# Attention beside a mixture of experts: PSUM banks divided anew between VectorE's and ScalarE's tiles

### What is the reference?

```python
# x is 8 x 512 x 128
xn = layernorm(x)
q, k, v = xn @ Wq, xn @ Wk, xn @ Wv              # 16 query heads and 8 key heads of 8
a_dot = softmax(q4 @ k4.T / sqrt(8)) @ v4        # per batch and head, 512 x 512
a_mem = (elu(q) @ memory) / (elu(q) @ memory_norm)
s = a_dot * (1 - w) + a_mem * w
# mixture: top 2 of 8 experts for each token
h1 = gelu(xn @ w1[e].T + b1[e])                  # 512 hidden
m  = sum over the two experts of gate * (h1 @ w2[e].T + b2[e])
out = x + s * silu(m)
```

### What does the change do?

Turned maxima, turned outputs, turned rows and results move to bank 6, one tile at a time. VectorE's ring of two pairs keeps the maxima and the hidden layer. ScalarE's tiles take banks 4 and 5 as one pair, read by one exponential of 1024 columns; the next scores wait until it is done. The copy of the turned rows moves from ScalarE to VectorE. `o_tmp` gets three buffers. The second half of the expert weights is loaded up to some slots earlier. The last part (sum of the two expert rows, tanh, silu, product, final sum) is done for one batch in each slot from slot 236 on instead of every second slot from 236 on, its second reload four slots after the first instead of eight, and GpSimd's final sums stand in the slots instead of behind the loop.

```diff
-RELOAD, FINAL = 230, 240
+RELOAD, FINAL = 230, 238
...
     for n in range(BLOCKS):
-        t = MOE_FIRST + MOE_STEP * n + 2
+        t = MOE_FIRST + MOE_STEP * n - 1
         if k == t + (6 - t) % 8:
...
-            for j in range(2):
-                scalar["exp", 2 * k + j] = len(scalar)
+            scalar["exp", k] = len(scalar)
...
-            vector["turned maxima", u] = len(vector)
+            small["turned maxima", u] = len(small)
...
-            vector["output", u] = len(vector)
+            small["output", u] = len(small)
...
-            scalar["rows", n] = len(scalar)
+            small["rows", n] = len(small)
...
-            vector["result", *nq] = len(vector)
+            small["result", *nq] = len(small)
...
-        o_tmp = sb("o_tmp", [P, TPB, 4, DH])
+        o_tmp = sb("o_tmp", [P, 3, TPB, 4, DH])
...
+            def last_sum(b):
+
+                r = slice(b * TPB, (b + 1) * TPB)
+                pool.wait_ge(f_prod, b + 1)
+                pool.tensor_tensor(att[:, r, :], att[:, r, :], xs[:, r, :], ALU.add).then_inc(fin_ready, 1)
+
             def slot(k):
+                b = k - 3 - FINAL
+                if 0 <= b < BATCH - 1:
+                    last_sum(b)
...
-                if FINAL <= k + 4 and (k - FINAL) % 2 == 0 and (k + 4 - FINAL) // 2 < BATCH:
-                    b = (k + 4 - FINAL) // 2
+                b = k + 2 - FINAL
+                if 0 <= b < BATCH:
...
-                    for t in (2 * k, 2 * k + 1):
-                        act.wait_ge(scalar_full, SCALAR["exp", t] + 1)
-                        if t % 4 == 0 and c >= 2:
-                            act.wait_ge(pv_psum, c - 1)
-                        A.activation(probs[:, t % 8, :], ps[:, scalar_bank("exp", t), :], ACT.Exp, scale=SCALE)\
-                         .then_inc(scalar_free, 1)
+                    c, j = k // 2, 2 * (k % 2)
+                    act.wait_ge(scalar_full, SCALAR["exp", k] + 1)
+                    if k % 2 == 0 and c >= 2:
+                        act.wait_ge(pv_psum, c - 1)
+                    A.activation(probs[:, 4 * (c % 2) + j:4 * (c % 2) + j + 2, :], ps[:, 4:6, :], ACT.Exp, scale=SCALE)\
+                     .then_inc(scalar_free, 1)
...
+                n = block_at(k, 0)
+                if n is not None:
+                    dve.wait_ge(small_full, SMALL["rows", n] + 1)
+                    V.tensor_copy(x_cols[:], ps[:, 6, :]).then_inc(small_free, 1)
...
-            def free_scalar(*item):
-
-                if SCALAR[item] >= 3:
-                    pe.wait_ge(scalar_free, SCALAR[item] - 2)
+            def free_small(*item):
+
+                if SMALL[item] >= 1:
+                    pe.wait_ge(small_free, SMALL[item])
...
-                    free_scalar("exp", 2 * k + 1)
+                    if k >= 1:
+                        pe.wait_ge(scalar_free, SCALAR["exp", k - 1] + 1)
```

More of the change, by code:

```diff
@@ L175, in readers @@
 def readers():
-    vector, scalar = {}, {}
+    vector, small, scalar = {}, {}, {}
     for k in range(-LEAD, LAST):
@@ L198, in readers @@
         if nq is not None:
-            vector["result", *nq] = len(vector)
-    return vector, scalar
-VECTOR, SCALAR = readers()
+            small["result", *nq] = len(small)
+    return vector, small, scalar
+VECTOR, SMALL, SCALAR = readers()
 def vector_bank(*item):
     return 2 * (VECTOR[item] % 2)
-def scalar_bank(*item):
-    return 4 + SCALAR[item] % 3
 def build(nc, x, wq, wk, wv_router, mem_block, mem_weight, w_experts, b1_experts, b2_experts, consts_in, out):
@@ L344, in build @@
         vector_full, vector_free = sem("vector_full"), sem("vector_free")
+        small_full, small_free = sem("small_full"), sem("small_free")
         scalar_full, scalar_free = sem("scalar_full"), sem("scalar_free")
@@ L453, in second_part @@
                 if n >= 2:
-                    sp.wait_ge(vector_free, VECTOR["result", n - 2, 3] + 1)
+                    sp.wait_ge(small_free, SMALL["result", n - 2, 3] + 1)
                 for h in range(2):
@@ L463, in maxima_rows @@
             def maxima_rows(u):
-                sp.wait_ge(vector_free, VECTOR["turned maxima", u] + 1)
+                sp.wait_ge(small_free, SMALL["turned maxima", u] + 1)
                 for row, part in ((24, m_hi), (25, m_lo)):
@@ L475, in slot @@
                     if u >= 1:
-                        sp.wait_ge(scalar_full, SCALAR["exp", 16 * u - 1] + 1)
+                        sp.wait_ge(scalar_full, SCALAR["exp", 8 * u - 1] + 1)
                     load_queries(u + 3)
@@ L483, in slot @@
                     sp.wait_ge(k_psum, BATCH)
-                if k in (RELOAD, RELOAD + 8):
-                    for b in range(4 * (k > RELOAD), 4 + 4 * (k > RELOAD)):
+                if k in (RELOAD, RELOAD + 4):
+                    for b in range(k - RELOAD, k - RELOAD + 4):
                         for i, tiles in enumerate((y_first, y_second)):
@@ L567, in result_rows @@
             def result_rows(n):
-                pool.wait_ge(vector_free, VECTOR["result", n, 3] + 1)
+                pool.wait_ge(small_free, SMALL["result", n, 3] + 1)
                 pool.tensor_copy(y_ids[:, n % 2, :], x_rows[:, n % 4, :, TOKEN]).then_inc(y_ids_ready, 1)
@@ L578, in result_rows @@
                                             in_=y_rows[:, q, :], in_offset=None).then_inc(y_stored, 16)
+            def last_sum(b):
+                r = slice(b * TPB, (b + 1) * TPB)
+                pool.wait_ge(f_prod, b + 1)
+                pool.tensor_tensor(att[:, r, :], att[:, r, :], xs[:, r, :], ALU.add).then_inc(fin_ready, 1)
             def slot(k):
+                b = k - 3 - FINAL
+                if 0 <= b < BATCH - 1:
+                    last_sum(b)
                 u = unit_at(k, 9)
                 if u is not None and u < UNITS - 1:
-                    pool.wait_ge(vector_free, VECTOR["output", u] + 1)
+                    pool.wait_ge(small_free, SMALL["output", u] + 1)
                     part = unit_columns(u)
-                    pool.tensor_tensor(part, part, o_tmp[:], ALU.add).then_inc(att_ready, 1)
+                    pool.tensor_tensor(part, part, o_tmp[:, u % 3], ALU.add).then_inc(att_ready, 1)
                     if u % 2 == 1 and has_unit(u + 3):
@@ L600, in _ @@
                 slot(k)
[L602 to L605, removed]
         @block.scalar
@@ L662, in slot @@
                 if has_pair(k):
-                    c = k // 2
-                    for t in (2 * k, 2 * k + 1):
-                        act.wait_ge(scalar_full, SCALAR["exp", t] + 1)
-                        if t % 4 == 0 and c >= 2:
-                            act.wait_ge(pv_psum, c - 1)
-                        A.activation(probs[:, t % 8, :], ps[:, scalar_bank("exp", t), :], ACT.Exp, scale=SCALE)\
-                         .then_inc(scalar_free, 1)
+                    c, j = k // 2, 2 * (k % 2)
[4 more added lines that the diff above has]
+                     .then_inc(scalar_free, 1)
                 u = unit_at(k, 8)
@@ L673, in slot @@
                     if u >= 1:
-                        act.wait_ge(vector_full, VECTOR["output", u - 1] + 1)
+                        act.wait_ge(small_full, SMALL["output", u - 1] + 1)
                     A.copy(pv_sb[:], ps[:, 7, :]).then_inc(pv_copied, 1)
[L676 to L683, removed]
+                b = k - FINAL
+                if 0 <= b < BATCH:
                     r = slice(b * TPB, (b + 1) * TPB)
@@ L818, in slot @@
                 if u is not None:
-                    bank = vector_bank("turned maxima", u)
-                    dve.wait_ge(vector_full, VECTOR["turned maxima", u] + 1)
+                    dve.wait_ge(small_full, SMALL["turned maxima", u] + 1)
                     if u >= 1:
                         dve.wait_ge(m_rows, 32 * u)
-                    V.tensor_copy(m_hi[:], ps[0:16, bank, 0:P]).then_inc(m_hi_ready, 1)
+                    V.tensor_copy(m_hi[:], ps[0:16, 6, 0:P]).then_inc(m_hi_ready, 1)
                     dve.wait_ge(m_hi_ready, u + 1)
-                    V.tensor_tensor(m_lo[:], ps[0:16, bank, 0:P], m_hi[:].bitcast(F32), ALU.subtract).then_inc(vector_free, 1)
+                    V.tensor_tensor(m_lo[:], ps[0:16, 6, 0:P], m_hi[:].bitcast(F32), ALU.subtract).then_inc(small_free, 1)
                 u = unit_at(k, 9)
                 if u is not None:
-                    dve.wait_ge(vector_full, VECTOR["output", u] + 1)
-                    o = ps[:, vector_bank("output", u), :].rearrange("p (t j d) -> p t j d", t=TPB, j=4)
+                    dve.wait_ge(small_full, SMALL["output", u] + 1)
+                    o = ps[:, 6, :].rearrange("p (t j d) -> p t j d", t=TPB, j=4)
                     V.reciprocal(rden[:], o[:, :, :, DH]).then_inc(o_chain, 1)
                     dve.wait_ge(o_chain, u + 1)
[L832 to L835, removed]
+                    if u >= 3:
+                        dve.wait_ge(att_ready, u - 2)
```

(47 more changed lines are left out.)

### What did one profiled run look like?

How to read it: one execution, slowest core, us unless ns; L and a number is a source line. 1 busy time by engine, 2 the same in 40 slices (tenths; PEclk the granted TensorE clock), 3 DMA queues, 4 the chain that set the end, 5 groups by cost and what they waited for, 6 DMA issues and landing times.

```text
span 682.5 us, 10883 instructions
## 1 busy us (share of the span) xinstructions
PE 526.0 (77%) x3444; PEld 265.1 (39%) x3444; DVE 496.3 (73%) x828; ACT 432.0 (63%) x723; POOL 220.2 (32%) x270
## 2 busy tenths in 40 slices
PE   0848557587888888988888889888898888877671
PEld 0814222133444444444444444444444444433220
DVE  5586787677677777777777777777777677757965
ACT  2525406558477767776777677667767676766871
POOL 3417757700123312331233123302321331123544
PEclk9968957989899999999999999999999999979975
DMA  9707644232213423343332234232342433301703
GB/s 269 233 7 229 180 140 111 84 104 69 72 55 112 121 67 98 95 111 98 94 106 86 74 102 127 62 87 64 113 119 68 112 84 91 88 30 46 220 16 108
DMA packets 69798, 70.83 MB, mean 104 GB/s; under 512 B 15984, under 2 KB 49008, under 8 KB 69744
## 3 DMA queue, kind: packets, MB, share of 16 engines
q1 hardware_dynamic: 65136, 60.65, 32.2%
q0 software_dynamic: 4608, 9.51, 4.2%
HBM read 45.85 MB, written 23.74 MB: 102 GB/s over the span
## 4 chain that ended last, share of the span: by engine, by line
PE 50%; DVE 22%; POOL 9%; issue 7%; DMA 4%; SPq 4%; ACT 3%; POOLq 0%; DVEq 0%
PE ps L1030 15%; DVE neg_max L815 15%; PE ps L967 13%; PE ps L1007 10%; POOL x_slots L564 9%; PE ps L1018 9%; DMA b_rows<-in_b_experts 2%; DVE h_f L840 2%; PE ps L908 1%; ACT probs L668 1%; DVE att L870 1%; SPq L426 1%; DMA xs<-in_x 1%; DMA x_slots<-xn,slots 1%; DVE xnT L861 1%
## 5 line engine op out<-in xcount | busy, mean ns | idle before, releaser
L668 ACT ACTIVATE probs<-ps 128x512 f32<-128x512 f32 x512 | 277.8, 595 | 185.5 <-PE ps L974 185.1
L815 DVE TENSOR_REDUCE neg_max<-ps 128x2 f32<-128x1024 f32 x256 | 312.6, 1225 | 61.4 <-PE ps L967 52.4
L967 PE MATMUL ps<-k_rot,q_stack 32*128 32x512 f32 x512 | 133.9, 521 | 53.4 <-DVE neg_max L815 28.2
L1030 PE MATMUL ps<-probs,v_pair 128*32 128x512 f32 x1024 | 143.3, 633 | 1.2 <-ACT probs L668 1.2
L974 PE MATMUL ps<-q_stack,k_rot 32*128 32x512 f32 x512 | 133.2, 515 | 2.1 <-ACT probs L668 2.1
L1018 PE MATMUL ps<-scratch,h_f 128*128 128x128 f32 x640 | 94.3, 292 | 32.7 <-DVE neg_max L815 26.5
L967 PEld LDWEIGHTS ps<-k_rot,q_stack 32*128 32x128 f32 x512 | 50.9, 191 | 176.4 <-issue 96.6
L1018 PEld LDWEIGHTS ps<-scratch,h_f 128*128 128x128 f32 x640 | 79.6, 195 | 54.2 <-DVE neg_max L815 35.9
L585 POOL TENSOR_TENSOR att<-att,o_tmp 128x128 f32<-128x128 f32 x31 | 14.8, 477 | 243.9 <-DVE o_tmp L834 243.8
L576 POOL DMA_INDIRECT y_tokens<-y_rows,y_ids x80 | 78.1, 976 | 33.4 <-issue 18.3
L1007 PE MATMUL ps<-x_cols,scratch 128*128 128x256 f32 x320 | 83.2, 398 | 1.5 <-ACT x_cols L681 0.9
(11 more groups left out here) (101 smaller groups left out, 391.6 us busy)
## 6 DMA issues: line engine op xcount, KB each, us to landing
scratch<-in_w_experts SPq DMA_DIRECT2D x80, 256.0 KB, 2.5
x_slots<-pads SPq DMA_DIRECT2D x20, 260.0 KB, 5.4
x_rows<-x_slots SPq DMA_DIRECT2D x20, 260.0 KB, 3.0
q_stack<-q_rows SPq DMA_DIRECT2D x128, 36.0 KB
q_rows<-q_split SPq DMA_DIRECT2D x16, 256.0 KB
b_rows<-in_b_experts SPq DMA_DIRECT2D x40, 64.0 KB
xs<-in_x SPq DMA_DIRECT2D x8, 256.0 KB, 4.6
k_rows<-k_split SPq DMA_DIRECT2D x16, 128.0 KB
```

The costliest lines, as they stand in the source:

```text
L668: A.activation(probs[:, t % 8, :], ps[:, scalar_bank("exp", t), :], ACT.Exp, scale=SCALE)\
L815: V.tensor_reduce(neg_max[:, u % 2, 4 * j + c:4 * j + c + 5:4], ps[:, bank:bank + 2, :], AX.X, ALU.max, negate=True).then_inc(vector_free, 1)
L967: ins = T.matmul(ps[:, bank + j - j0, :], q_stack[r, u % 4, P * c:P * (c + 1)], k_rot[r, u // 2 % 3, :], start=True, stop=True)
L1030: ins = T.matmul(ps[32 * j:32 * j + 32, 7, :], v_pair[:, u // 2 % 2, c, VW * j:VW * j + 32], probs[:, 4 * (c % 2) + j, :], start=(c == 0), ...
```

### What were the times without the change?

| What | Value |
| --- | --- |
| Time, median of 3 runs | 683.78 us (683.52 to 685.32) |
| The profiled execution: own time, span | 684.34 us, 682.5 us |
| TensorE matmul, busy | 526.0 us, 77% |
| VectorE, busy | 496.3 us, 73% |
| ScalarE, busy | 432.0 us, 63% |
| GpSimd, busy | 220.2 us, 32% |
| Busy in 400 to 500 us: TensorE, VectorE, ScalarE | 86.66, 74.07, 69.69 us |
| Granted clock of TensorE in 400 to 500 us, in 660 to 682.5 us | 0.98, 0.69 |

### What was expected?

Three engines go round together once a slot, TensorE nearest to being the bound; +2.3 us a block, +46 us over 20 blocks, about 8 us outside them, about 6 back at the end: 730 us, between 708 and 750.

### What happened to the run time?

Run time went up by 14.3%.

The changed kernel takes 782.89 us in the median of four runs (778.79 to 786.80); the kernel before took 684.55 us (683.52 to 688.07). The ratio is 1.143, with a 95% interval of 1.135 to 1.150. The change makes the kernel slower by some 98 us.

A forecast was written before the change was run, and what follows sets the result against it.

The forecast's parts named there:

- the clock: TensorE's granted clock: the forecast gave it no term and no cost.
- the end of the kernel: Behind the blocks: final sums done earlier were to give back about 6 us.
- the queue for the one bank: Odd slots with a turned tile: the result waits for VectorE, 0.42 us each, 2.5 times a block, +1.05 us.
- The loop over ScalarE's one pair: Next scores wait for the whole exponential: sums slots lose 0.31 us, four times a block, +1.24 us.
- a slot's floor: Shortest slot in the blocks: 0.58 + 1.03 + 0.14, about 1.75 us; a sums slot took 1.44 us.
- Ahead of the blocks and behind them: Some 40 slots outside the blocks: about 8 us added, about 6 given back at the end.
- The way to the other side: Exponential's loop within 1.45 us, few collisions waiting: about 670 us; faster by over 0.3% had chance 0.06.
- collisions: Small tiles meeting in an odd slot, where one must wait for the bank; few waiting would favour about 670 us.

### Why was the prediction wrong: right in direction, too small?

The forecast was slower, 730 us within 708 to 750; the time is 782.9 us. The direction held, but the forecast loss was about half of the measured one. The step that failed first is that every matmul was counted at the speed it had before: the clock was put at nothing, and it cost some 30 us. Two terms were also mis-sized: the end of the kernel, taken as a gain of 6 us, lost 8, and the queue for the one bank cost 28 us instead of 21. Of the shortfall of some 52 us the clock makes 30, the end 14, the queue 7 and the stretch ahead of slot 32 another 5; smaller terms took back about 4.

**What decided the outcome.** The change gave TensorE two new waits and, mostly through one of them, a lower clock. The first wait, and the dearer, is the queue for the one bank of the small tiles (turned maxima, turned outputs, turned rows, results). In slots 32 to 231, called the blocks here, two small tiles met in one slot 48 times, and there TensorE stood still until VectorE had read the first. With turned maxima, turned outputs and results put back into VectorE's ring, and the rest of the change kept, the kernel took 732.0 us instead of 782.9: the queue, with the lower clock behind it, costs 50.9 us. The second is ScalarE's single pair, whose whole exponential the next scores wait for. Of the 47.6 us that remain (732.0 against 684.5 of before) 23.6 lie in the sums slots of the blocks and are this wait; 8.2 lie ahead of the blocks, where it is the main cause too, and the rest, in the hidden-layer slots and behind the blocks, isn't shown to be its work. The queue belongs to the schedule, not to the bank: with turned maxima and outputs moved into even slots, where but for one slot no other small tile stands, the kernel took 681.6 us, just below before. That gains more than the queue had cost, since the kernel before too paid 2.91 us where a turned tile met a result. Now the result's slot takes 1.75 us, and a turned output adds 0.27 us to a plain sums slot, turned maxima nothing.

**The loop over ScalarE's one pair: right.** The forecast built a slot's floor of 1.75 us from 0.58 us to the exponential, an estimated 1.03 for it and 0.14 back, and charged 0.31 us for each slot with weighted sums. Measured: 1.75 us, with the exponential at 1.02. With matmuls that nobody reads put into the waits for the bank, so that the clock stayed up, the 78 sums slots of the blocks cost 23.7 us more than before (137.3 against 113.6); the forecast had 24.8.

**The queue for one bank: right in kind, too small.** The forecast charged 0.42 us for each of 50 meetings, 21 us. With the clock kept up by the added matmuls, a turned tile with a result costs 3.40 instead of 2.91 us, close to that. But nine of the 48 slots hold a turned tile and gathered rows, and these went from 1.82 to 2.96 us, 1.1 and not 0.42: rows used to lie in ScalarE's ring and never queued with a turned tile. Together 28.1 us (161.5 against 133.4).

**The clock: the term that was missing.** In the changed kernel TensorE waits 1.2 to 1.9 us for the bank in these 48 slots, and behind 18 of them the next slot starts at half clock, with scores of 0.57 to 0.79 us instead of 0.50. In one case the granted clock is 1.00 from 385.8 to 389.8 us, TensorE then stands still for 1.59 us, and from 391.6 to 395.5 us it is 0.62, on the way to the lower of its two levels. The same sums take 1.94 instead of 1.06 us. Before, waits in these slots lasted up to 1.1 us, two longer ones (1.36 and 2.11 us) apart, and the clock was 0.98 to 1.00 from 165 to 565 us. When three or four matmuls that nobody reads were put into each of these waits, the slots took nearly as long (3.40 against 3.51 to 3.58 us), the clock came back to 1.00 and the time fell by 33.2 us to 749.7 us. In the blocks the clock's part is 30.2 us (543.9 less 513.7). The loop alone brings little of it, but adds to it: with the loop kept and turned maxima, outputs and results back in VectorE's ring 3 slots of 200 ran at half clock (5 before) and the clock fell inside three more; with the queue kept and half of the exponentials left out 17, with both 32.

**Ahead of the blocks and behind them: too small.** The forecast gave 8 us for some 40 slots there and took back 6 for the earlier final sums. Measured: 13.2 us ahead and 8 us behind. Ahead, the loop is the larger part: the stretch was 8.2 us longer than before with the tiles back in VectorE's ring and 8.7 with the waits filled, but 2.1 us shorter with exponentials of half length. The other 5 us or so went when the waits for the bank were taken away or filled. In the changed kernel the clock there was 0.67 between 130 and 170 us (0.91 before). For the end no run takes its parts asunder: it was 6 to 10 us longer in all five variants, also with the short exponentials, with nearly the same matmuls at a granted clock of 0.54 to 0.69 instead of 0.78. What the earlier final sums gave or cost there, and why the clock fell, stays open.

The way to the other side that the forecast named, a loop that closes within 1.45 us with few collisions that wait, did not occur in the changed kernel. What the forecast there called collisions could be removed without a shorter loop, and that alone reached before's time.

### What carries over to other kernels?

Count how many tiles of a ring meet in one slot before its depth is cut: the same single bank gave 681.6 us with its tiles spread over odd and even slots and 782.9 us when two met in one in 48 slots. Releasing a pair by one instruction makes the next user wait for the whole of it; here 0.59 us to the first release became 1.02 us. The third bank of ScalarE's ring went in the same change, and no run shows what two instructions over the pair of banks would have cost. (The Trainium skill, "Perfetto Trace Analysis", section "Optimizing Scalar/DVE Operations", says that where ScalarE or VectorE isn't saturated but causes bubbles on other engines, breaking up instructions may let work complete sooner; the 0.31 us that a sums slot lost when two exponentials became one is in line with it.) And where TensorE gets a new wait, price the matmuls behind it at the lower clock as well: here that was 30 us of 98.

### What did the hardware show that was not expected?

Waits of 1.2 to 1.9 us, each in a slot otherwise full of matmuls, were followed by half clock in 18 of 48 cases, and 32 of 200 slots in all ran at it, against 5 before. Matmuls that nobody reads, put into the waits, made the kernel 33 us faster. One exponential over 1024 columns took 1.02 us, two over 512 columns 1.09 us back to back: merging them saved 0.07 us of ScalarE's time, and with the third bank gone as well TensorE lost 0.31 us in each sums slot.
